# The causal mask of an attention stage: added to the scores by DVE instead of by TensorE products

### What does this kernel compute?

```python
x = L0_attn_input_seq                         # (8, 512, 128): batch, tokens, features
...
h = _layernorm(x, axis=-1) * (1 + ca) + sa
x = x + ga * _L0_attn_ref(h, ...)              # an LSTM cell's steps over the 8 batches
h = _layernorm(x, axis=-1) * (1 + cb) + sb
x = x + gb * _L0_ffn_ref(h, ...)               # 8 experts, 2 chosen, SwiGLU
...
h = _layernorm(x, axis=-1) * (1 + ca) + sa
x = x + ga * _L1_attn_ref(h, ...)
h = _layernorm(x, axis=-1) * (1 + cb) + sb
x = x + gb * _L1_ffn_ref(h, ...)               # 8 experts, 2 chosen, linear

def _L1_attn_ref(x, qkv_w, qkv_b, out_w, out_b):        # 16 heads of 64
    qkv = jnp.einsum('bse,ehd->bshd', x, qkv_w) + qkv_b
    q, k, v = jnp.split(qkv, 3, axis=-1)
    logits = jnp.einsum('bqhd,bkhd->bhqk', q, k)
    logits = logits / jnp.sqrt(jnp.asarray(q.shape[-1], logits.dtype))
    mask = jnp.tril(jnp.ones((q.shape[1], q.shape[1]), dtype=jnp.bool_))
    logits = jnp.where(mask, logits, _large_negative_number(logits.dtype))
    probs = jax.nn.softmax(logits, axis=-1)
    attn = jnp.einsum('bhqk,bkhd->bqhd', probs, v)
    return jnp.einsum('bqhd,hde->bqe', attn, out_w) + out_b
```

### What was edited?

The mask becomes a 128x128 float32 tile in SBUF, built by POOL in the setup. PE makes only the scores. At the start of each burst's maximum DVE adds the mask in PSUM to the diagonal blocks of both heads (128x256 elements for the first two bursts, 128x512 for the third), waits for its own addition to finish, and then takes the maxima as before. Some places of the steady tables B, C, D, E and F move by one to a few places, and one of F's PSUM banks is another; the tables of the first and last batches stay.

```diff
--- before.py
+++ after.py
@@ -94,26 +94,26 @@
          PE=dict(q=8, k=11, S=(14, 22, 29), T=(27, 37, 41), V=(50, 46, 41, 41), o=54),
          ACT=dict(q=8, x=(19, 27, 32), T=(28, 38, 43), k=12, attn=51),
          DVE=dict(m=(15, 21, 31), r=(20, 30, 34), T=(None, None, None), k=None),
-         POOL=dict(n=(18, 19, 36)),
+         POOL=dict(n=(18, 19, 35)),
          bank=dict(S=(3, 3, 3), T=(5, 5, 5), q=5, k=3, ap=1))
 E = dict(pitch=10,
          PE=dict(G=0, h3=2, h1=6, w2=19, turn=171),
-         ACT=dict(G=0, t=7, out=168),
-         DVE=dict(u=3, v=8, res=172, g=9),
+         ACT=dict(G=1, t=7, out=169),
+         DVE=dict(u=3, v=8, res=173, g=9),
          POOL=dict(s=None),
          bank=dict(h1=(0, 0), h3=(0, 0), G=0, y=2))
 F = dict(PE=dict(turn=197, V=(203, 203, 206, 208, 208, 214, 216, 224)),
          ACT=dict(ln=198),
          DVE=dict(ln=(186, 2), lo=199),
-         bank=dict(V=(5, 6, 5, 6, 5, 6, 5, 6), turn=7))
+         bank=dict(V=(5, 4, 5, 6, 5, 6, 5, 6), turn=7))
 C = dict(pitch=2,
-         PE=dict(res=59, turn=78, logit=80, gt=100, G=168, P=170, out=199),
-         ACT=dict(attn=48, aff=79, exp=89, gh=103, out=190),
-         DVE=dict(res=60, ln=(60, 1), top=80, gates=96, glo=101, P=168, out=200),
+         PE=dict(res=60, turn=78, logit=80, gt=100, G=168, P=170, out=199),
+         ACT=dict(attn=48, aff=79, exp=95, gh=103, out=190),
+         DVE=dict(res=61, ln=(61, 1), top=79, gates=93, glo=101, P=168, out=200),
          bank=dict(cG=(6, 6), cy=2, res=7, turn=7, logit=7, gt=7, out=7))
 D = dict(PE=dict(turn1=36, gate=(52, 55, 56, 61), res=83, turn2=102, logit=130, gt=149),
-         ACT=dict(aff1=37, gate=(52, 54, 58, 61), cell=72, out=77, aff2=106, hi=159, exp=129, gh=155),
-         DVE=dict(ln1=(16, 1), inc=56, cell=61, hid=75, res=82, ln2=(85, 1), lo=161, top=128, gates=146, glo=157),
+         ACT=dict(aff1=37, gate=(52, 54, 58, 61), cell=72, out=77, aff2=106, hi=159, exp=128, gh=155),
+         DVE=dict(ln1=(16, 1), inc=56, cell=61, hid=75, res=82, ln2=(85, 1), lo=160, top=128, gates=147, glo=155),
          bank=dict(turn1=7, gate=(7, 7, 7, 7), res=7, turn2=7, logit=7, gt=7))
 
 
@@ -295,8 +295,7 @@
 
 
         ident = sb("ident", [P, P])
-        mask_b = sb("mask_b", [P, 2, P], BF16)
-        eye_b = sb("eye_b", [P, DH], BF16)
+        mask = sb("mask", [P, P])
         sel_r = sb("sel_r", [P, NE, P], F32R)
         lstm_w = sb("lstm_w", [P, 4 * P])
         lstm_u = sb("lstm_u", [P, 4 * P])
@@ -386,7 +385,6 @@
         o += NE * P
         b2_f = arena[:, o:o + P]
         silu_t = arena[0:16, o + P:o + 2 * P]
-        mask_f = arena[:, o + 2 * P:o + 4 * P].rearrange("p (c q) -> p c q", c=2)
         o += 4 * P
         mod_f = arena[:, o:o + 96].rearrange("p (l j b) -> p l j b", l=2, j=6)
         mod_s = arena[:, o + 96:o + 112].rearrange("p (a b) -> p a b", a=2)
@@ -419,7 +417,7 @@
                      vlc=1, vlg=1, aex=1, vgt=1, agh=1, vgl=1, chain=1),
             E=events("E", aG=NE, at=NM, vu=NM, vv=NM, gs=NM, gg=NM, pw2=NM, ays=1, vx=1),
             F=events("F", vz=1, ah=2, vhl=1, aV=4, vV=4, chain=1),
-            B=events("B", aq=NP, kk=NP, vnm=4 * NP, aex=8 * NP, vr=3 * NP, gP=4 * NP,
+            B=events("B", aq=NP, kk=NP, vms=3 * NP, vnm=4 * NP, aex=8 * NP, vr=3 * NP, gP=4 * NP,
                      T0=NP, T1=NP, T2=NP, T3=NP, ao=NP),
             C=events("C", ays=2, vx=2, vz=1, ah=1, vlc=1, vlg=1, aex=1, vgt=1, agh=1,
                      vgl=1, vxg=NE, py1=NE, store=16, chain=1))
@@ -553,6 +551,15 @@
             bank = table("B", it)["bank"]["S"][burst_of(i)]
             return psum[:, bank:bank + 2, at:at + (TILES[i] + 1) * P]
 
+        def diagonal(it, s):
+
+
+            bank = table("B", it)["bank"]["S"][s]
+            if len(BURSTS[s]) == 1:
+                at = tile_column(BURSTS[s][0]) + TILES[BURSTS[s][0]] * P
+                return psum[:, bank:bank + 2, at:at + P]
+            return psum[:, bank:bank + 2, P:3 * P].rearrange("p a (c q) -> p a c q", c=2)
+
         def tile_prob(i):
 
             q = TILES[i]
@@ -633,32 +640,30 @@
             pool.memset(rows, 0.0).then_inc(su_pool, 1)
             pool.memset(b2_f, 0.0).then_inc(su_pool, 1)
             pool.memset(ident[:], 0.0).then_inc(su_pool, 1)
-            pool.memset(mask_f, 0.0).then_inc(su_pool, 1)
+            pool.memset(mask[:], 0.0).then_inc(su_pool, 1)
             pool.memset(sel_f, 0.0).then_inc(su_pool, 1)
             pool.wait_ge(su_pool, 5)
             pool.affine_select(out=ident[:], in_=ident[:], compare_op=ALU.not_equal, fill=1.0,
                                base=0, pattern=[[-1, P]], channel_multiplier=1).then_inc(su_pool, 1)
 
-            for a in range(2):
-                half = mask_f[a * DH:(a + 1) * DH]
-                pool.wait_ge(su_pool, 6 + a)
-                pool.affine_select(out=half, in_=half, compare_op=ALU.is_ge, fill=MASKED, base=0,
-                                   pattern=[[-DH, 2], [1, P]], channel_multiplier=-1).then_inc(su_pool, 1)
+            pool.wait_ge(su_pool, 6)
+            pool.affine_select(out=mask[:], in_=mask[:], compare_op=ALU.is_ge, fill=MASKED, base=0,
+                               pattern=[[-1, P]], channel_multiplier=1).then_inc(su_pool, 1)
 
             for n in range(2):
-                pool.wait_ge(su_pool, 8 + n)
+                pool.wait_ge(su_pool, 7 + n)
                 pool.affine_select(out=sel_f, in_=sel_f, compare_op=ALU.not_equal, fill=1.0,
                                    base=-32 * n, pattern=[[-1, NE], [0, P]],
                                    channel_multiplier=1).then_inc(su_pool, 1)
 
             pool.memset(of_expert, 1.0).then_inc(su_pool, 1)
-            pool.wait_ge(su_pool, 11)
+            pool.wait_ge(su_pool, 10)
             pool.affine_select(out=of_expert, in_=of_expert, compare_op=ALU.is_ge, fill=0.0, base=0,
                                pattern=[[-RANK, NE]], channel_multiplier=1).then_inc(su_pool, 1)
-            pool.wait_ge(su_pool, 12)
+            pool.wait_ge(su_pool, 11)
             pool.affine_select(out=of_expert, in_=of_expert, compare_op=ALU.is_ge, fill=0.0, base=RANK - 1,
                                pattern=[[RANK, NE]], channel_multiplier=-1).then_inc(su_pool, 1)
-            pool.wait_ge(su_pool, 13)
+            pool.wait_ge(su_pool, 12)
             for name in ("w1", "w3", "w2"):
                 pool.wait_ge(su_w["a" + name[1]], 16)
                 for n in range(2):
@@ -1132,6 +1137,11 @@
 
             def b_max(it, j, s):
                 full(dve, it, f"S{j}_{s}_1")
+                blocks = diagonal(it, s)
+                m = mask[:].unsqueeze(1).broadcast_to([P, 2, P]) if len(BURSTS[s]) == 1 else \
+                    mask[:].unsqueeze(1).unsqueeze(1).broadcast_to([P, 2, 2, P])
+                done("B", "vms", dve.tensor_tensor(blocks, blocks, m, ALU.add))
+                need(dve, it, "B", "vms", 3 * j + s)
                 for i in BURSTS[s]:
                     done("B", "vnm", dve.reduce_max(negmax[:, j % 2, i, :], tile_scores(it, i), AX_X, negate=True))
 
@@ -1248,10 +1258,7 @@
             for m in mod:
                 dve.memset(m[:], 0.0)
             link(dve.memset(lstm_h[:], 0.0))
-            dve.wait_ge(su_pool, 10)
-            for a in range(2):
-                dve.tensor_copy(eye_b[a * DH:(a + 1) * DH, :], ident[a * DH:(a + 1) * DH, a * DH:(a + 1) * DH])
-            dve.tensor_copy(mask_b[:], mask_f)
+            dve.wait_ge(su_pool, 9)
             dve.tensor_copy(sel_r[:], sel_f)
 
             dve.wait_ge(su_silu, 1)
@@ -1553,12 +1560,8 @@
                 for i in BURSTS[s]:
                     q, at = TILES[i], tile_column(i)
                     for a in range(2):
-                        pe.matmul(dst[a][:, at:at + (q + 1) * P], qs[half[a], j % 2, q * P:(q + 1) * P],
-                                  ks[half[a], j % 2, 0:(q + 1) * P], start=True, stop=False)
-                    for c in range(2):
-                        for a in range(2):
-                            ins = pe.matmul(dst[a][:, at + q * P + c * DH:at + q * P + (c + 1) * DH],
-                                            mask_b[half[a], c, :], eye_b[half[a], :], start=False, stop=(c == 1))
+                        ins = pe.matmul(dst[a][:, at:at + (q + 1) * P], qs[half[a], j % 2, q * P:(q + 1) * P],
+                                        ks[half[a], j % 2, 0:(q + 1) * P], start=True, stop=True)
                 filled(ins, it, f"S{j}_{s}_1")
 
             def b_turn(it, j, s):
@@ -1682,7 +1685,7 @@
             pe.wait_ge(su_zero, 1)
             for _ in range(6):
                 u_fill()
-            pe.wait_ge(su_pool, 10)
+            pe.wait_ge(su_pool, 9)
             pe.wait_ge(su_misc, 3)
             pe.transpose(psum[:, 0, 0:P], rows, ident[:]).then_inc(su_rows, 1)
```

### Where does the old version spend its time?

The page is one execution under the profiler, slowest core; times in us unless marked ns, Lnnn a source line. Parts: engine busy times, 40 slices in busy tenths (PEclk is TensorE's granted clock), DMA queues, the critical chain, the costliest instruction groups (busy, mean ns, idle before and its releaser), DMA issues.

```text
span 1418.8 us, 21054 instructions
## 1 busy us (share of the span) xinstructions
PE 1326.5 (94%) x7250; PEld 789.2 (56%) x7250; DVE 835.6 (59%) x2223; ACT 788.5 (56%) x1862; POOL 331.5 (23%) x279
## 2 busy tenths in 40 slices
PE   7897899999999999999999999999999999988885
PEld 5764555555555655555565555555565555555442
DVE  5777645565756566565756666565756565444234
ACT  1323465666665656565665666555665656566640
POOL 3000122222222222212222222222222222223320
PEclk8998899999999999999999999999999999999996
DMA  8400000000000000000000000000000000000000
GB/s 218 134 1 1 1 1 1 1 1 1 1 1 1 16 1 1 1 16 1 1 1 1 16 1 2 1 15 1 1 1 0 9 1 1 1 8 1 1 8 8
DMA packets 20418, 16.93 MB, mean 12 GB/s; under 512 B 5893, under 2 KB 16602, under 8 KB 20186
## 3 DMA queue, kind: packets, MB, share of 16 engines
q1 hardware_dynamic: 19760, 14.75, 3.7%
q10 hardware_dynamic: 554, 0.84, 0.2%
HBM read 13.49 MB, written 2.10 MB: 11 GB/s over the span
## 4 chain that ended last, share of the span: by engine, by line
PE 80%; DVE 8%; ACT 7%; issue 4%; ACTq 0%; DMA 0%; POOL 0%; POOLq 0%; DVEq 0%
PE psum L1556 12%; PE psum L1585 10%; PE psum L1571 10%; PE psum L1366 7%; PE psum L1516 7%; PE psum L1368 5%; PE psum L1367 5%; PE psum L1616 4%; ACT arena L822 3%; PE psum L1599 3%; DVE negmax L1136 2%; PE psum L1485 2%; PE psum L1486 2%; PE psum L1607 2%; PE psum L1362 2%
## 5 line engine op out<-in xcount | busy, mean ns | idle before, releaser
L675 POOL TENSOR_TENSOR arena<-arena,rden 128x1024 f32<-128x1024 f32 (+3 forms) x256 | 318.1, 1253 | 1031.2 <-DVE rden L1142 1031.2
L822 ACT ACTIVATE arena<-psum,negmax 128x512 f32<-128x512 f32 (+3 forms) x512 | 263.6, 526 | 179.5 <-DVE negmax L1136 174.0
L1136 DVE TENSOR_REDUCE negmax<-psum 128x2 f32<-128x1024 f32 (+3 forms) x256 | 204.5, 820 | 114.1 <-PE psum L1560 112.5
L1556 PE MATMUL psum<-ks,qs 64*128 64x512 f32 (+3 forms) x1024 | 199.1, 478 | 14.7 <-ACT arena L822 11.8
L837 ACT ACTIVATE arena<-psum 128x1024 f32<-128x1024 f32 (+3 forms) x256 | 173.5, 707 | 45.3 <-PE psum L1571 44.3
L1571 PEld LDWEIGHTS psum<-ident,arena 128*128 128x128 f32 x1280 | 142.5, 140 | 70.2 <-issue 54.5
L1585 PE MATMUL psum<-arena 128*64 128x128 f32 (+3 forms) x1024 | 180.3, 452 | 1.0 <-DVE x L1163 0.9
L1571 PE MATMUL psum<-ident,arena 128*128 128x128 f32 x1280 | 177.1, 277 | 2.2 <-POOL arena L675 1.3
L1102 DVE SCALAR_TENSOR_TENSOR vg<-psum,cols,tmp_u 128x512 f32<-128x512 f32 x128 | 96.0, 750 | 91.5 <-ACT act_t L778 88.6
L1516 PE MATMUL psum<-vg,w2t 128*128 128x512 f32 x256 | 137.0, 617 | 2.4 <-DVE vg L1109 2.4
L778 ACT ACTIVATE act_t<-psum,half_b 128x512 f32<-128x512 f32 x128 | 88.5, 691 | 91.1 <-PE psum L1368 90.5
(11 more groups left out here) (233 smaller groups left out, 2002.5 us busy)
## 6 DMA issues: line engine op xcount, KB each, us to landing
x<-in_L_attn_input_seq SPq DMA_DIRECT2D x8, 256.0 KB, 3.7
arena<-in_L_ffn_w_out SPq DMA_DIRECT2D x2, 1024.0 KB, 5.4
out_x<-x SPq DMA_DIRECT2D x8, 256.0 KB, 2.3
arena<-in_L_attn_qkv_w SPq DMA_DIRECT2D x1, 1536.0 KB, 8.1
arena<-in_L_ffn_W SPq DMA_DIRECT2D x1, 1024.0 KB, 5.9
wo<-in_L_attn_out_w SPq DMA_DIRECT2D x1, 512.0 KB, 9.0
act_t<-in_L_wmod ACTq DMA_DIRECT2D x1, 384.0 KB, 4.3
vg<-in_L_wmod ACTq DMA_DIRECT2D x1, 384.0 KB, 5.4
```

Of the source, the lines that this page charges most:

```text
L675: done("B", "gP", pool.tensor_tensor(p, p, rden[:, j % 2, i, :].unsqueeze(2).broadcast_to([P, 2, (TILES[i] + 1) * P]), ALU.mult))
L822: done("B", "aex", act.activation(tile_prob(i)[:, a], tile_scores(it, i)[:, a], ACT.Exp, bias=negmax[at], accum_out=den[at]))
L1136: done("B", "vnm", dve.reduce_max(negmax[:, j % 2, i, :], tile_scores(it, i), AX_X, negate=True))
L1556: pe.matmul(dst[a][:, at:at + (q + 1) * P], qs[half[a], j % 2, q * P:(q + 1) * P], ks[half[a], j % 2, 0:(q + 1) * P], start=True, stop=False)
```

### How long did it take before?

| | |
|---|---|
| time, median of 3 (lowest to highest) | 1420.3 us (1419.88 to 1421.02) |
| time of the profiled execution, its span | 1420.48 us, 1418.8 us |
| PE busy (matmul) | 1326.5 us, 94% |
| PE weight loads | 789.2 us, 56% |
| DVE busy | 835.6 us, 59% |
| ACT busy | 788.5 us, 56% |
| POOL busy | 331.5 us, 23% |
| mean granted clock of PE | 0.978 |

### Faster or slower?

Slower: a run takes 3.1% more time than it did.

The changed kernel takes 1463.0 us (median of 4 runs, 1462.96 to 1465.39) against 1420.09 us: a ratio of 1.0308, interval 1.029 to 1.0325. It is 43 us slower.

A forecast was written before the change was run, and what follows sets the result against it. TensorE (PE), busy 94% of the span, was taken as the bound. From 1420.09 us, 38 us of products came off and about 27 us for additions (24 us loop, 3 us other) went on: 1409 us, range 1390 to 1428.

The forecast's parts named there:

- 24 us in the loop from the first burst's scores to the second's: First to second burst: in roughly 28 of 39 pairs the scores wait for the exponentials, which the addition delays.
- 3 us for everything else: DVE's order: additions ahead of the expert products cost a few us more, taken as 3 us.
- Products worth 0.16 us per tile, 38 us in all: PE's bursts: dropping 16 mask products per head pair saves 0.6 us per pair, 38 us over 64 pairs.
- DVE's 98 us fit, as it sat 41% idle: DVE: three additions per pair, about 1.5 us or 98 us in all, fit as throughput into its idle time.
- Only the first burst's addition lengthens a loop that PE waits for: First to second burst: only there the added latency does not hide; those pairs save 0.1 us, the others about 0.5 us.
- The forecast 0.36 us longer loop: First to second burst: addition 0.42 us, about 0.1 us until the maximum, less 0.16 us of products, makes 0.36 us.
- The new places change little: Steady tables: the new places of steps outside the bursts change little; no size given.
- The strongest way to the other side: DVE near 70% busy delays tmp_u and vg by 0.3 us per pair, giving 1430 us; slower had 0.22.

### Why was the prediction wrong?

The prediction was 1409 us in a range of 1390 to 1428, faster with a chance of 0.68. The kernel takes 1463.0 us, 43 us more than before. The sum took 38 us off for the mask products that PE no longer does, and put about 27 us on for DVE's additions: 24 us in the loop from the first burst's scores to the second's, and 3 us for everything else. Measured, the two were 13.5 and 60.5 us.

**The main cause.** The scores of each pair of heads come in three groups, called bursts, and all three write the same two PSUM banks. The three additions per head pair, one at each burst, 99.5 us of DVE work, cost 60.5 us of time: with no mask anywhere the kernel took 1404.5 us, and with nothing but the additions put in it took 1465.05 us (places of before in both). Taking the products off PE gave back only 13.5 us (1418.0 to 1404.5 us). PE is the busiest engine, but it takes its work in a fixed order, and each delay of DVE or ACT at a place where PE needs their result stops it: its idle time rose from 92.3 to 133.7 us. The additions cost in two ways. They occupy DVE, so that other results PE waits for come later, and they delay the maxima and exponentials, which keep the scores' PSUM banks occupied.

**Products worth 0.16 us per tile, 38 us in all: mis-sized.** The stretch from the first product's start to the next matmul's, 0.18 us, was read as the products' price. By its record the last of the scores still ran in it, to 0.01 us after the next matmul's start. What counts is from the scores' start to the next instruction's: in a first burst 1.12 us with the products and 1.06 us without, in all three bursts of a pair together 0.32 us less. Leaving products and additions out together made the kernel 13.5 us faster. That is 0.2 us per pair against 0.6.

**DVE's 98 us fit, as it sat 41% idle: the durations right, the conclusion wrong.** The additions took 0.43 and 0.69 us, 99.5 us in all. This step failed most: the estimate of 3 us for what they delay in DVE's order was far too low. With work of about that length put after the maxima, where the exponentials do not wait for it, the kernel took 1437 to 1441 us, 33 to 36 us above the one without any mask. PE's wait for DVE's tmp_u, ahead of an expert product, rose from 7.5 to 22.7 us in it. The work aside was recorded as up to 125 us, 28 us of it held beside POOL's normalization, so this is an upper side. With operations of two elements, 29 us of own work and the same 28 us of holding, it was 12 us; less these, some 21 us remain as the lower side, an estimate. DVE's idle time was time in which it waited for PE or ACT, and not slack of the results that PE waits for next.

**Only the first burst's addition lengthens a loop that PE waits for: a missing term.** The forecast 0.36 us longer loop was fair where PE waits in it: the shortest first to second burst went from 4.13 to 4.54 us. The addition itself and the 0.1 us until the maximum starts were put slightly too high together (0.52 us, measured 0.47), and the saved products too high by 0.10 us. PE's wait at the second burst over the whole kernel rose from 10.7 to 19.8 us. But 24 us for this loop were too many, as most pairs do not wait there as long: the mean of all pairs grew by 0.21 us. What the sum overlooked is the third burst. Its addition is the longest, and the key projection of the next pair writes one of the two banks of the scores, so PE waits for the third burst's exponentials: 5.7 us before, 14.7 us after. ACT's gate copy comes later behind them too. With DVE's work of the third burst alone put after the maxima, the kernel took 1448 and 1449 us in two such runs in place of 1465, and PE's wait at the key projection was 4.3 us. So the place of this one burst's addition cost at least 16 to 17 us, since the work put after the maxima was recorded longer than the addition (49 and 59 us against 44). Having the other two ahead of the maxima rather than behind them cost about 8 us more.

**The new places change little: right.** With the new places alone the kernel took 1419.7 us against 1418.0, ratio 1.0008 (0.9996 to 1.002). With the additions on the old places it took 1465.05 us, with them on the new ones 1463.0.

**The strongest way to the other side** named tmp_u and vg, delayed by 0.3 us in each pair, for 1430 us. It named a real wait, as PE's wait for tmp_u rose from 7.5 to 14.4 us in the changed kernel. The time was 33 us too low: the products gave back less, and the third burst's exponentials and ACT's gate copy were not in it.

The Trainium skill, Perfetto Trace Analysis, section Matmuls, advises to rotate independent matmul groups through different PSUM banks, so that one group's evacuation overlaps the next group's matmuls. The trace agrees: both waits for exponentials that grew, 9 us each, are at groups that share the scores' banks.

What stays open: how much of the 60.5 us is DVE's occupied time and how much is exponentials that come later. The runs put 24 to 28 us on the second, but with a filler that was too long on the first. By the estimate above the first is 21 to 36 us and the second 24 to 40 us. Not fully explained is also why PE's recorded busy time is 18 us higher with additions than without any mask (1327.6 against 1309.2 us) for the same matmuls. Part is the clock, 0.974 against 0.979: in two runs with work after the maxima the mean clock was 0.982 and 0.973 and PE's busy time 1313.6 and 1325.6 us. At that rate, an estimate, 0.005 is worth 7 us. Some groups that wait more are also recorded longer, such as the key projection (518 ns before, 540 ns after). No run put the key projection into a bank that the scores do not use, so its wait is shown to follow the third burst's exponentials, but what another bank would give back is not.

### What carries over to other kernels?

An instruction taken from the busiest engine is worth at most the distance between the starts of its neighbours with and without it (20 us here, of which 13.5 us came), not its record; small products behind a long stream may be nearly free. Work moved to an engine that is 40% idle costs whatever the next consumer of each later result in that engine's order has to wait, so list for every place of insertion who waits behind it, and which other groups share the buffer that it keeps occupied. Where PE runs in a fixed order and its waits already name DVE and ACT in several rows, an addition ahead of each of them adds up, though DVE is busy only 63% of the time. A stand-in put elsewhere to measure occupied time must itself be checked in the trace: here it was held beside POOL, which the real additions are not.

### What did the runs show of the hardware?

**DVE beside POOL.** A DVE operation of 512 elements that read the same SBUF tile (the mask) as both operands took 0.68 us alone and 1.26 us when it started while POOL's 1.47 us normalization ran; it ended 0.55 us after POOL did (752.46 us plus 0.55 is 753.01). The mean of 64 was 943 ns, with tensor_tensor (942) and scalar_tensor_tensor alike. The length hardly matters: such operations that started while POOL ran and were held ended about 0.02 us after POOL's with 2 elements, 0.28 us with 256 and 0.55 us with 512, so they seem to wait for the end of POOL's operation and then to do nearly all of their reading. POOL's operation was no longer for it (1.47 us with 768 elements in every run). The additions to PSUM, with one operand in PSUM and one in SBUF, are not held: of the 64 of the third burst 32 started while POOL ran, and they took 0.685 to 0.700 us. The experts' vg from act_t and vg also has two operands in SBUF and a mean of 691 ns in the same kernel, but it says nothing on this, as none of its 128 operations ran beside POOL's normalization in any of the traces. The kernel before has a held operation of its own, a tensor_scalar of 4 elements from varF to varF. It takes 170 ns alone, and in 7 of 8 cases, where it started beside POOL, 1.9 us (shortest, median and longest in ns):

```profile
L1000 DVE TENSOR_SCALAR varF<-varF x8: 170/1896/1898, 142.6 to 1242.3; 128x4 f32<-128x4 f32 x8
```

All the held operations read and write SBUF alone. But not every such one is held: the batch-norm statistics of x (128 elements) took 0.28 us in the 4 cases that started beside POOL as in the 28 others. What divides the operations within SBUF was not tested by a run of its own. By the Trainium skill, VectorE: DVE Perf Modes, section on the TRN2 errata, a float32 tensor_tensor of N elements takes (N+151)/0.96 ns. Worked out from it, as an estimate, are 424 and 691 ns for 256 and 512. The additions to PSUM agree (432 and 690 ns), as do, within 3%, the additions aside that were not held (415 and 681 ns). The held ones do not.

**PE's clock.** Before, the granted clock was 1.00, the 2.4 GHz level, in every stretch of 10 us from 160 to 1200 us. In the changed kernel it fell in three. Windows of one such place (busy us of each engine, then the granted clock):

```profile
695.00:700.00 5.00, 3.83 (x19) 3.17 (x18) 1.68 (x10) 2.79 (x10) 1.61 (x2) 0.88 0.00 0
700.00:705.00 5.00, 5.00 (x26) 3.13 (x24) 3.52 (x12) 2.06 (x3) 0.00 (x0) 0.78 0.01 3
```

PE had waited 1.17 of 5 us in the window in which the clock fell to the 1.2 GHz level, for part of both windows. Between 160 and 1200 us no stretch of 10 us fell in the three traces without added DVE work (the kernel before, the new places alone, no mask), and one to nine fell in each of the eight traces with it. So waits of PE cost a second time, here a few us. The four executions of the additions on the old places spread with it: 1461.24, 1463.03, 1467.07 and 1471.51 us at mean clocks of 0.978, 0.976, 0.970 and 0.968.
